# First scan: the second half's B product is written over row B in PSUM, and the C product is made for both halves at once

### What is the reference?

```python
x_dbl = jnp.einsum('bld,ed->ble', x, W_xproj)
delta_raw, Bm, Cm = jnp.split(x_dbl, [R, R + N], axis=-1)
delta = jax.nn.softplus(jnp.einsum('blr,dr->bld', delta_raw, W_dt) + b_dt)
dA = jnp.exp(jnp.einsum('bld,dn->bldn', delta, A))
dBx = jnp.einsum('bld,bln->bldn', delta * x, Bm)
def step(h, inp):
    dA_t, dBx_t, C_t = inp
    h = dA_t * h + dBx_t
    y_t = jnp.einsum('bdn,bn->bd', h, C_t)
    return (h, y_t)
```

### Which lines change?

The B product of a pair's second half no longer goes to the half's buffer in SBUF: it overwrites row B in PSUM, and the second scan reads it there and writes its result to SBUF. The C product of the first half at tick 2 is dropped; at tick 6, behind the second scan, one instruction of 128 x 2048 multiplies both halves by row C, read twice through a broadcast view. Row B of the next pair is made by TensorE one tick later, at tick 7 ahead of the transposes, and waits for the second scan; row C of the next pair and the addition to `y` wait for the double product.

```diff
         def b_product(pe, pair):
 
             if pair:
-                pe.wait_ge(bx_done, 2 * pair)
+                pe.wait_ge(da_free, 2 * pair)
             rows_product(pe, pair // 2, BROW, pair, b_full)
 
         def c_product(pe, pair):
 
             if pair:
-                pe.wait_ge(hc_ready, 2 * pair)
+                pe.wait_ge(hc_ready, pair)
             rows_product(pe, N0 + pair // 2, CROW, pair, c_full)
...
             for t in range(TICKS0):
                 q, part = divmod(t, TILE)
+                pair = (t + 1) // (2 * UNIT)
+                if t % (2 * UNIT) == 2 * UNIT - 1 and pair < UN // 2:
+                    b_product(pe, pair)
                 if part == 1 and q < NT0:
                     hid_transposes(pe, q)
                 if part == 1 and q + 2 < NT0:
                     x_transposes(pe, q + 2)
-                pair = (t + 2) // (2 * UNIT)
-                if t % (2 * UNIT) == 2 * UNIT - 2 and pair < UN // 2:
-                    b_product(pe, pair)
                 if t and t % (2 * UNIT) == 0:
                     c_product(pe, t // (2 * UNIT))
...
                 h = h_pair[pair % 3][:, hf, :]
+                bx = both(BROW) if hf else h
                 if t % UNIT == 0:
...
-                    nc.vector.tensor_tensor(h, dx[:, hf, at], both(BROW), ALU.mult).then_inc(bx_done, 1)
+                    nc.vector.tensor_tensor(bx, dx[:, hf, at], both(BROW), ALU.mult).then_inc(bx_done, 1)
                 if t % UNIT == 1:
                     v.wait_ge(da_ready, u + 1)
                     v.wait_ge(bx_done, u + 1)
-                    nc.vector.tensor_tensor_scan(h, dA[:, u % 2, :], h, 0.0, ALU.mult, ALU.add).then_inc(da_free, 1)
-                if t % UNIT == 2:
+                    nc.vector.tensor_tensor_scan(h, dA[:, u % 2, :], bx, 0.0, ALU.mult, ALU.add).then_inc(da_free, 1)
+                if t % UNIT == 2 and hf:
+                    pair_h = h_pair[pair % 3]
                     v.wait_ge(c_full, pair + 1)
                     v.wait_ge(da_free, u + 1)
-                    nc.vector.tensor_tensor(h, h, both(CROW), ALU.mult).then_inc(hc_ready, 1)
+                    nc.vector.tensor_tensor(pair_h, pair_h, both(CROW).unsqueeze(1).to_broadcast([P, 2, LB]), ALU.mult).then_inc(hc_ready, 1)
 
         def add_scan(pool, pair):
 
-            pool.wait_ge(hc_ready, 2 * pair + 2)
+            pool.wait_ge(hc_ready, pair + 1)
```

### Where does the old version spend its time?

The page is one execution under the profiler, slowest core; times in us unless marked ns, Lnnn a source line. Parts: engine busy times, 40 slices in busy tenths (PEclk is TensorE's granted clock), DMA queues, the critical chain, the costliest instruction groups (busy, mean ns, idle before and its releaser), DMA issues.

```text
span 1248.6 us, 18530 instructions
## 1 busy us (share of the span) xinstructions
PE 1013.1 (81%) x6024; PEld 590.7 (47%) x6024; DVE 915.4 (73%) x1506; ACT 490.4 (39%) x1114; POOL 450.2 (36%) x333
## 2 busy tenths in 40 slices
PE   3987997778888887765677768999989988889895
PEld 2354455444444444434334534555555554555453
DVE  4758667999998989996486655776667566755486
ACT  2200226455554454540221054534554344444442
POOL 0000102888887878750450102322222222223210
PEclk9989999999998889986888889999999999998898
DMA  6950352877878877977700233433333333234324
GB/s 223 368 143 1 102 106 86 158 149 150 166 150 150 158 145 146 163 132 206 168 5 0 44 84 85 109 79 92 92 84 84 85 80 88 69 84 108 80 31 136
DMA packets 107091, 143.25 MB, mean 115 GB/s; under 512 B 30022, under 2 KB 97334, under 8 KB 102710
## 3 DMA queue, kind: packets, MB, share of 16 engines
q0 software_dynamic: 30368, 77.92, 32.1%
q1 hardware_dynamic: 76630, 64.14, 18.5%
HBM read 72.80 MB, written 39.46 MB: 90 GB/s over the span
## 4 chain that ended last, share of the span: by engine, by line
PE 45%; DVE 24%; issue 9%; DMA 8%; POOL 7%; ACT 6%; ACTq 0%; SPq 0%; DVEq 0%; POOLq 0%
PE bank L686 6%; DMA sum<-yo,to_i 5%; PE bank L1844 4%; PE bank L1433 4%; PE bank L1426 4%; PE bank L698 4%; POOL sum L1163 3%; DVE xnT L1144 3%; PE bank L1888 3%; POOL xg L1170 3%; PE bank L1827 2%; PE bank L1874 2%; DVE cv L2089 2%; PE bank L1910 2%; PE bank L1836 2%
## 5 line engine op out<-in xcount | busy, mean ns | idle before, releaser
L1498 POOL DMA_INDIRECT sum<-yo,to_i x48 | 77.8, 1621 | 355.8 <-ACT yo L1453 351.0
L1170 POOL DMA_INDIRECT xg<-xn_d,token_i x80 | 103.8, 1297 | 176.8 <-DVE to_i L460 93.9
L1163 POOL DMA_INDIRECT sum<-yo,to_i x80 | 148.1, 1851 | 39.6 <-DMA sum<-yo,to_i 19.4
L1011 PE MATMUL bank<-areaA,xgT 128*128 x320 | 123.8, 513 | 15.1 <-issue 9.6
L1028 PE MATMUL bank<-areaA,hidT 88*128 x320 | 92.8, 414 | 40.5 <-ACT hidT L1076 34.4
L2034 DVE TENSOR_TENSOR areaD<-areaD,gb 128x512 f32<-128x512 f32 x128 | 87.4, 689 | 39.4 <-ACT areaD L1981 34.5
L1144 DVE TENSOR_TENSOR_SCAN xnT<-areaB,xnT 128x1024 f32<-128x1024 f32 x42 | 96.2, 2290 | 3.3
L1981 ACT ACTIVATE areaD<-bank 128x512 f32<-128x512 f32 x128 | 76.1, 594 | 44.1 <-PE bank L1836 42.5
L1028 PEld LDWEIGHTS bank<-areaA,hidT 88*128 88x128 f32 x320 | 56.0, 195 | 74.7 <-issue 70.1
L686 PE MATMUL bank<-xnT,areaB 128*128 128x512 f32 x192 | 86.8, 599 | 0.8 <-DVE y L716 0.8
L1011 PEld LDWEIGHTS bank<-areaA,xgT 128*128 128x128 f32 x320 | 58.3, 200 | 58.4 <-issue 42.2
(11 more groups left out here) (338 smaller groups left out, 2164.4 us busy)
## 6 DMA issues: line engine op xcount, KB each, us to landing
y<-xnT POOLq DMA_DIRECT2D x21, 1024.0 KB
wst<-gu_f SPq DMA_DIRECT2D x96, 176.0 KB
y<-areaB POOLq DMA_DIRECT2D x11, 1024.0 KB
wst<-down_f SPq DMA_DIRECT2D x48, 176.0 KB
areaA<-in_gu SPq DMA_DIRECT2D x2, 2816.0 KB
gu_f<-in_gu POOLq DMA_DIRECT2D x1, 5632.0 KB, 17.2
sum<-yo SPq DMA_DIRECT2D x2, 2176.0 KB, 16.4
down_f<-in_down POOLq DMA_DIRECT2D x1, 2816.0 KB, 23.0
```

The costliest lines, as they stand in the source:

```text
L1011: last = nc.tensor.matmul(bank[:, GB + q % 2, 0:2 * FI], xgT[:, q % 2, k, :], wgu0_of(e, k), start=(k == 0), stop=(k == KD - 1))
L1163: nc.gpsimd.indirect_dma_start(sum0_d[q % 2], bass.IndirectOffsetOnAxis(ap=to_i[:, q:q + 1], axis=0), yo[:, q % 5, :], None, compute_op=AL ...
L1170: nc.gpsimd.indirect_dma_start(xg[:, q % 5, :], None, xn_d[0], bass.IndirectOffsetOnAxis(ap=token_i[:, q:q + 1], axis=0)).then_inc(s.gathe ...
L1498: nc.gpsimd.indirect_dma_start(sum1_d, bass.IndirectOffsetOnAxis(ap=to_i[:, q:q + 1], axis=0), yo[:, q % 4, :], None, compute_op=ALU.add). ...
```

### What were the times without the change?

| | before |
|---|---|
| measured, median of 3 | 1246.53 us |
| profiled execution | 1250.39 us |
| its span | 1248.6 us |
| TensorE busy | 1013.1 us (81%) |
| VectorE busy | 915.4 us (73%) |
| ScalarE busy | 490.4 us (39%) |
| GpSimd busy | 450.2 us (36%) |

### Did it help?

Change in run time: +0.61%.

The changed kernel took 1254.33 us (median of 20 runs, 1246.56 to 1266.53) and the kernel before, beside it, 1245.93 us (20 runs, 1240.88 to 1252.21): ratio 1.0061, 95% interval 1.0044 to 1.0079. By the medians it is 8.4 us slower.

The account below looks back on a forecast made before the run. VectorE was taken to set the pace where the change acts. 8 us saved, less 2 us for PSUM and 3 us for waits, gave 3 us gained: 1243.5 us, range 1237 to 1253.

Parts of the forecast that it names:

- The saving in VectorE's own work: VectorE's scans and C products per pair: 7.06 us before, 6.80 after; 0.26 us saved, 8 us over 32 pairs.
- the charge for waits: VectorE stalling where TensorE's clock is low and gate/up products are slower: 3 us charged, mostly after 380 us.
- less slack for the silu: Row-C product waits for the double product, 1.1 us later; the silu's slack falls from about 1.7 to 0.6 us.
- the clock would carry the loss: Slack holds at full clock; at low clock a gate/up product took 2.71 instead of 1.41 us, and VectorE stalls.
- 2 us for writing the B product to PSUM and scanning from there: VectorE's B product and second scan using PSUM: 0 to 2 us extra taken, 2 in the net; no row measured it.
- The case for slower: TensorE becomes the limit, stalling 0.4 us or more in every pair, about 1252 us; chance of slower 0.26.
- two late points: In each pair, TensorE's row-C product waits for the double product and its row-B product for the second scan.

### Why was the prediction wrong?

The forecast was 1243.5 us, a small gain, in a range of 1237 to 1253. The kernel takes 1254.33 us, ratio 1.0061 (1.0044 to 1.0079).

**The main cause** is that the double C product holds up TensorE's next row C. TensorE makes row C of the next pair at that pair's first tick and there waits for the C product of the pair before; the gate/up and down products of the experts stand behind it in program order, and VectorE needs their tanh later. The double product does work ahead of that release which VectorE used to do after it. With a C product for each half again and all else of the change kept, the kernel took 1236.5 us instead of 1254.3 (ratios to the kernel before 0.9946 and 1.0061). With the double product kept and nothing moved but TensorE's row-C product, two ticks later, where the double product is done, it took 1235.5 us (ratio 0.9919), and the stage of the first scan shrank from 406.8 to 383.3 us.

**The saving in VectorE's own work was right.** The sum gave 0.26 us per pair, 8 us in all, from one instruction and one dependent start less. In the trace the double product takes 2.285 us in place of 2 x 1.22. In the run with row C later the undisturbed pairs took 10.7 and 10.9 us from first scan to first scan, where the kernel before had 10.9 and 11.2. What no run shows is that this saving reaches the kernel's time. Even with row C later the double product gave 1235.5 us, and single C products with row C at its old tick 1236.5, with overlapping intervals (0.9892 to 0.9947, 0.9919 to 0.9973). There VectorE's waits for a tanh were 17.4 us against 10.8.

**The step that failed is the charge for waits: 3 us were taken, and the trace shows 18.8.** VectorE's waits before silus, which need the tanh behind TensorE's gate/up product, rose from 16.9 us in 13 waits to 35.7 in 34. Less the 8 us saved, that makes the kernel about 11 us slower, between the 8.4 us of the medians and the 15.0 us by which the stage grew in this pair of traces. The prediction did name the mechanism, row C released late and less slack for the silu. But the pattern of pairs (eight ticks) and expert tiles (three ticks) repeats every 24 ticks and has eight silus, and it costed one of them, the silu at tick 20, where it found 0.6 us of slack left at full clock. VectorE waited 4.7 us even there, where it had never waited before. At tick 5 there was no slack to lose: ten of the 13 waits of the kernel before stand there. From the end of a pair's last C product to that silu the expert chain took 7.35 us before and 7.37 after, at full clock; VectorE's wait went from 0.34 to 1.48 us, by just the C product that had moved ahead. In those ten waits the sum went from 14.2 to 22.6 us. The profile of before could have been asked where in the pattern its waits stand, and the delay charged in full wherever there is a wait already.

**That the clock would carry the loss was wrong.** The prediction put the stalls where TensorE's clock is low. Its mean granted clock from 207 to 557 us was 0.94 before and 0.95 after. Nor did the waits come mostly after 380 us: up to there they rose from 7.0 to 19.9 us, 12.9 of the 18.8, at a clock of 0.98 before and 0.94 after. The wait of 1.48 us stands in a stretch where the clock was 1.00 in both. What the slightly lower clock up to 380 us adds is not separated.

**PSUM cost nothing, and in one variant it gained.** The prediction took 2 us for writing the B product to PSUM and scanning from there. The product took 1222 ns against 1216 and the scan 2287 against 2292. And with row C later, putting the B product back into SBUF cost 13 us: 1248.7 against 1235.5 us, ratios 1.0041 and 0.9919. In the kernel as changed the gain does not show: the double product alone, with the B product in SBUF and row B at its old tick, had 1.0045, the whole change 1.0061, with overlapping intervals.

**The case for slower was half right.** It spoke of two late points at which TensorE is tied to VectorE, of 0.4 us in every pair and of 1252 us. That this is near 1254.3 is partly luck: apart from 2.5 us at the first two silus of all, the waits stand at four places of the eight, 22.6 of the 35.7 us at one. The late row C is enough for a loss: the double product without the late row B still gave 1250.7 us (1.0045, 1.0010 to 1.0080). The late row B is not: put alone into the kernel before, with its wait for the second scan, it gave 1240.6 us (0.9972, 0.9944 to 1.0000). Whether it adds to the loss beside the double product is not settled: with the double product alone the tanh waits were 28.2 us, with the whole change 35.7, but the ratios have overlapping intervals.

**What stays open.** No run has row C two ticks later with single C products, so how much of the 19 us is the loss taken back, and how much the later row C would give any of these kernels, is not separated. With the double product and the B product in SBUF, row C two ticks later brought nothing that can be measured (ratio 1.0045, then 1.0035). There TensorE waited 11.5 us for gathers in four waits and GpSimd was busy 284 of 350 us; with B in PSUM and row C later GpSimd was busy 251. The late release of row C is not the only way in which the double product costs: with the B product in SBUF and the late row B, it gave 1248.7 us even with row C later (1.0014 to 1.0067), and single C products with row C at its old tick gave 1240.6 (0.9944 to 1.0000). That GpSimd is the limit with B in SBUF is read from the traces and not isolated.

### What carries over to other kernels?

Merging two instructions delays whoever waits for the first one, and can move work from behind a release to ahead of it, as the first half's C product was here. Before merging, look at each consumer: here the row was not needed before tick 6 of the next pair, yet TensorE asked for it at tick 0, and since it works through its list in order, everything behind the row came late. Then test the merge against the best kernel without it: here that difference was 1 us and within the noise, though the merge saves 8 us of VectorE's work. When two loops of different length share engines that work in order, cost a change at every place of their common period, and begin with the places where the profile already shows waits.

### What did the runs show of the hardware?

Indirect DMAs issued by GpSimd take longer when VectorE is running a scan with both inputs in SBUF. In the changed kernel's trace, 17 gathers that began under such a scan averaged 1.61 us, up to 2.73; 22 that began under a scan with one input in PSUM averaged 1.00 us, and 30 that began under a product or a silu, which have one input in PSUM, 1.01 us. Scatters showed the same: 14 under a scan with both inputs in SBUF averaged 2.52 us, 8 under a scan with one input in PSUM 1.58. The scans themselves took 2.29 us either way. The Trainium skill, "SBUF — State Buffer", section "Who interferes with whom", states that a VectorE instruction with two SBUF inputs contends with a GpSimd instruction that reads SBUF; the trace agrees, with an indirect gather as the GpSimd instruction (1.61 against 1.00 us). The gather takes its row numbers from SBUF (`token_i`); that this read is what waits is not shown.
